# A new order of the opening and the attention on all engines of a gated cross-attention and LoRA-mixture kernel

## What was changed

The exponentials' sums go to two spare columns of the energies' PSUM bank instead of an SBUF tile, and what waited for the exponentials to reuse that bank waits for the reciprocals. VectorE takes the second tile's statistics between the first tile's maxima and normalizes the second tile in two pieces. GpSimd makes skip_w and the second deviation first and waits for the second normalization before its first division, and for xf of the second tile before a part of its low parts. ScalarE copies v, takes tanh earlier, copies the high parts of A later, and copies one transposed probability tile of the first tile; VectorE copies the first one of the second tile. xf of the second tile is centred wholly by VectorE, in two parts in place of three. The low part of A's group 1 goes from GpSimd to VectorE; of B, VectorE takes the first four chunks (it took the last two) and GpSimd the last four. TensorE gets 6 and 4 filler matmuls around the first skip product.

```diff
-    xf_parts = [[(0, 1), (2, 3)], [(0,), (1,), (2, 3)]]
-    ps_xt = [[bank[2], bank[4]], [bank[0], bank[1], bank[5]]]
+    xf_parts = [[(0, 1), (2, 3)], [(0, 1), (2, 3)]]
+    ps_xt = [[bank[2], bank[4]], [bank[0], bank[5]]]
...
             deviation_x(0)
+            scale_skip()
+            deviation_x(1)
+            pool.wait_ge(xn_made[1], 2)
             divide(0, 0)
-            scale_skip()
             divide(0, 1)
-            deviation_x(1)
             divide(0, 2)
             divide(0, 3)
-            low_a0(0)
             for q in range(CHUNKS - 1):
                 divide(1, q)
+            low_a0(0)
             pool.wait_ge(wr_hi_made, 1)
             nc.gpsimd.tensor_tensor(wr_hl[:, :, 1], wr_raw[:], wr_hl[:, :, 0].bitcast(F32), ALU.subtract).then_inc(wr_lo_made, 1)
+            pool.wait_ge(xf_made[1], 2)
             low_a0(1)
-            low_a(1)
             deviation_x1(0)
             deviation_x1(1)
             for g in range(2, GROUPS):
-                low_a(g)
-            for j in range(KR_CHUNKS - 2):
+                for s in range(2):
+                    low_a(g, s)
+            for j in range(KR_CHUNKS // 2, KR_CHUNKS):
                 low_b(j)
...
                     w = nc.scalar.activation(prob[t][:, q, b, :], ps_e[t][q][:, b * M:(b + 1) * M], ACT.Exp,
-                                             bias=minus_max[t][:, q, b:b + 1], accum_out=prob_sum[t][:, q, b:b + 1])
+                                             bias=minus_max[t][:, q, b:b + 1], accum_out=ps_e[t][q][:, 2 * M + b:2 * M + b + 1])
...
             exps(0, 0)
-            exps(0, 1)
             act.wait_ge(vs_in, 16)
             nc.scalar.activation(tanh_g[:], g_both, ACT.Tanh).then_inc(tanh_made, 1)
+            exps(0, 1)
             exps(0, 2)
             exps(0, 3)
+            act.wait_ge(tanh_made, 1)
+            act.wait_ge(v_made, 1)
+            nc.scalar.activation(v[:].rearrange("p t c -> p (t c)"), ps_v[:, 0:TILES * P], ACT.Copy,
+                                 scale=tanh_g[:, 0:1]).then_inc(v_copied, 1)
+            for q in range(CHUNKS):
+                exps(1, q)
+            copy_pt(0, 1)
             high_a0(0)
             high_a0(1)
-            split_a(1)
-            for q in range(CHUNKS):
-                exps(1, q)
             act.wait_ge(wr_in, 16)
             nc.scalar.activation(wr_hl[:, :, 0], wr_raw[:], ACT.Copy).then_inc(wr_hi_made, 1)
-            copy_pt(1, 0)
             copy_pt(1, 1)
             copy_pt(1, 2)
             center(0, 0)
             center(0, 1)
             high_xft(0, 0)
-            center(1, 2)
             high_xft(0, 1)
             high_xft(1, 0)
             high_xft(1, 1)
-            high_xft(1, 2)
+            split_a(1)
             square(0)
             square(1)
...
-                nc.vector.reciprocal(prob_rec[t][:, q, :], prob_sum[t][:, q, :]).then_inc(rec_made[t], 1)
+                nc.vector.reciprocal(prob_rec[t][:, q, :], ps_e[t][q][:, 2 * M:2 * M + 2]).then_inc(rec_made[t], 1)
...
             largest(0, 0)
             largest(0, 1)
+            statistics(1)
             largest(0, 2)
+            mean(1)
+            reciprocals(0, 0)
             largest(0, 3)
-            reciprocals(0, 0)
-            statistics(1)
+            normalize(1, slice(0, P))
+            normalize(1, slice(P, N))
             reciprocals(0, 1)
-            mean(1)
-            dve.wait_ge(v_made, 1)
-            dve.wait_ge(tanh_made, 1)
-            nc.vector.tensor_scalar(v[:].rearrange("p t c -> p (t c)"), ps_v[:, 0:TILES * P], tanh_g[:, 0:1], None, ALU.mult).then_inc(v_copied, 1)
             reciprocals(0, 2)
-            normalize(1)
             reciprocals(0, 3)
...
             reciprocals(1, 2)
-            copy_pt(0, 2, 3)
             reciprocals(1, 3)
             divide_last()
+            copy_pt(1, 0, 1)
             add_x_first()
...
             low_xft(1, 0)
             low_xft(1, 1)
-            low_xft(1, 2)
+            low_a1()
             copy_score_t()
...
             make_gates()
-            low_b_last()
+            low_b(0)
             multiply(0)
             multiply(1)
             low_hg(0)
+            low_b(1)
+            low_hg(1)
             multiply(2)
-            low_hg(1)
             multiply(3)
...
             value(0)
             value(1)
+            keep_busy(6, bank[7])
             skip(0, 0)
             skip(0, 1)
+            keep_busy(4, bank[3])
             for q in range(CHUNKS):
                 energies(1, q)
```

More of the change, by code:

```diff
@@ L93, in build_program @@
     prob = per_tile("prob", [P, CHUNKS, 2, M])
-    prob_sum = per_tile("prob_sum", [P, CHUNKS, 2])
     prob_rec = per_tile("prob_rec", [P, CHUNKS, 2])
@@ L175, in build_program @@
     a_lo_made = sem("a_lo_made")
-    last_b_lo_made = sem("last_b_lo_made")
+    first_b_lo_made = sem("first_b_lo_made")
+    a1_lo_made = sem("a1_lo_made")
     b_lo_made = sem("b_lo_made")
@@ L198, in build_program @@
     pt_copied = sems("pt_copied")
+    pt_copied_act = sems("pt_copied_act")
     squared = sems("squared")
@@ L285, in divide, with low_a @@
                                         ALU.mult).then_inc(norm_made[t], 1)
-            def low_a(g):
+            def low_a(g, s):
+                chunks = slice(s * HALVES, (s + 1) * HALVES)
                 pool.wait_ge(a_hi_made, g)
-                nc.gpsimd.tensor_tensor(a_lo[:, g], a_raw[:, g], a_hi[:, g].bitcast(F32), ALU.subtract).then_inc(a_lo_made, 1)
+                nc.gpsimd.tensor_tensor(a_lo[:, g, chunks], a_raw[:, g, chunks], a_hi[:, g, chunks].bitcast(F32), ALU.subtract).then_inc(a_lo_made, 1)
             def low_b(j):
-                pool.wait_ge(b_hi_made, j // 2 + 2)
+                pool.wait_ge(b_hi_made, j // 2 + 1)
                 nc.gpsimd.tensor_tensor(b_lo[:, j], b_raw[:, j], b_hi[:, j].bitcast(F32), ALU.subtract).then_inc(b_lo_made, 1)
@@ L355, in copy_pt @@
                 nc.scalar.activation(prob_t[t][:, first:last + 1].rearrange("p q b n -> p (q b n)"),
-                                     ps_pt[t][part][:, 0:(last - first + 1) * 2 * P], ACT.Copy).then_inc(pt_copied[t], 1)
+                                     ps_pt[t][part][:, 0:(last - first + 1) * 2 * P], ACT.Copy).then_inc(pt_copied_act[t], 1)
             def center(t, part):
                 cols = part_columns(t, part)
-                act.wait_ge(x1_made[t], 1 if t == 0 else 2)
+                act.wait_ge(x1_made[t], 1)
                 nc.scalar.activation(xf[t][:, cols], signed_x1[t][:, cols], ACT.Identity, bias=minus_x1_sum[t][:],
@@ L371, in square @@
                     act.wait_ge(xf_made[t], 2)
-                act.wait_ge(xf_by_act[t], 2 if t == 0 else 1)
+                else:
+                    act.wait_ge(xf_by_act[t], 2)
                 if t > 0:
@@ L428, in _ @@
             exp_scores(1)
-            split_b(3)
             split_b(0)
             split_b(1)
+            split_b(2)
+            split_b(3)
             copy_gates()
@@ L434, in _ @@
             high_hg(1)
-            split_b(2)
             high_hg(2)
@@ L514, in scale_gates @@
             def scale_gates(t):
+                if t == 0:
+                    dve.wait_ge(tanh_made, 1)
                 dve.wait_ge(ln2_step[t], 2)
@@ L571, in low_hg, with low_a1, low_b @@
                                         hgt_hi[:, own].rearrange("p j n -> p (j n)").bitcast(F32), ALU.subtract).then_inc(hgt_lo_made, 1)
[L573 to L576, removed]
+            def low_a1():
+                dve.wait_ge(a_hi_made, 1)
+                nc.vector.tensor_tensor(a_lo[:, 1], a_raw[:, 1], a_hi[:, 1].bitcast(F32), ALU.subtract).then_inc(a1_lo_made, 1)
+            def low_b(g):
+                own = slice(2 * g, 2 * g + 2)
+                dve.wait_ge(b_hi_made, g + 1)
+                nc.vector.tensor_tensor(b_lo[:, own], b_raw[:, own], b_hi[:, own].bitcast(F32), ALU.subtract).then_inc(first_b_lo_made, 1)
             def finish(t, n):
@@ L662, in energies @@
                 if q < 2:
-                    pe.wait_ge(xn_made[t], 2 if t == 0 and q > 0 else 1)
+                    pe.wait_ge(xn_made[t], q + 1)
                 if (t, q) == (0, 3):
@@ L667, in energies @@
                 if (t, q) in ((1, 2), (1, 3)):
-                    pe.wait_ge(exp_made[0], 1 if q == 2 else 3)
+                    pe.wait_ge(rec_made[0], 1 if q == 2 else 3)
                 nc.tensor.matmul(ps_e[t][q][:, 0:2 * M], xn[t][:, q * P:(q + 1) * P],
@@ L676, in skip @@
                 if (t, s) == (1, 0):
-                    pe.wait_ge(exp_made[1], 1)
+                    pe.wait_ge(rec_made[1], 1)
                 cols = slice(s * N // 2, (s + 1) * N // 2 + t * s)
@@ L689, in turn_prob @@
                     pe.wait_ge(v_copied, 1)
-                else:
-                    pe.wait_ge(pt_copied[0], min(part, 1) + 2)
+                elif part == 0:
+                    pe.wait_ge(pt_copied[0], 2)
+                elif part == 1:
```

(18 more changed lines are left out.)

## What the kernel has to compute

```python
def _L0_xattn_ref(pcd_up, pcd_down, Wq, Wk, Wv, Wskip):
    q = jnp.einsum('oc,bcn->bon', Wq, pcd_up)
    k = jnp.einsum('oc,bcm->bom', Wk, pcd_down)
    v = jnp.einsum('oc,bcm->bom', Wv, pcd_down)
    ...
    energy = jnp.einsum('bcn,bcm->bnm', q, k) / scale
    attention = jax.nn.softmax(energy, axis=-1)
    x = jnp.einsum('bnm,bcm->bcn', attention, v)
    skip = jnp.einsum('oc,bcn->bon', Wskip, pcd_up)
    return skip + x

def _L0_ffn_ref(x, A, B, Wr):
    K, TOPK, RANK = (64, 16, 16)
    ...
    scores = xf @ Wr.T
    top_vals, top_idx = jax.lax.top_k(scores, TOPK)
    gates = jax.nn.softmax(top_vals, axis=-1)
    G = jnp.zeros((N, K), xf.dtype).at[jnp.arange(N)[:, None], top_idx].set(gates)
    h = jnp.einsum('nd,krd->nkr', xf, A)
    out = jnp.einsum('nkr,kdr->nd', h * G[:, :, None], B)
    return (out * SCALING).reshape(*prefix, -1)

x = x + jnp.tanh(g_xattn[0]) * _L0_xattn_ref(_layernorm(x, axis=-1), ctx_1024, Wq, Wk, Wv, Wskip)
x = x + jnp.tanh(g_ffn[0]) * _L0_ffn_ref(_layernorm(x, axis=-1), A, B, Wr)
```

## Where the time went without the edit

| | before |
|---|---|
| time, median of 3 runs | 54.56 us (54.44 to 55.18) |
| time of the profiled execution | 54.59 us |
| its span, slowest core (core 2) | 52.7 us |
| spans of the eight cores | 50.3 to 52.7 us |
| mean granted TensorE clock, cores 1, 2 and 6 | 0.967, 0.968, 0.967 |
| mean granted TensorE clock, other cores | 0.995 to 1.000 |
| PE busy | 45.3 us (86%) |
| VectorE, ScalarE, GpSimd busy | 26.8, 25.7, 27.4 us |
| TensorE's share of the chain that ended last | 70% |
| data moved | 5.84 MB |

### Profiler output for the unedited kernel

How to read it: one execution, slowest core, us unless ns; L and a number is a source line. 1 busy time by engine, 2 the same in 40 slices (tenths; PEclk the granted TensorE clock), 3 DMA queues, 4 the chain that set the end, 5 groups by cost and what they waited for, 6 DMA issues and landing times.

```text
span 52.7 us, 1184 instructions; the slowest of 8 cores (50.3 to 52.7 us)
## 1 busy us (share of the span) xinstructions
PE 45.3 (86%) x341; PEld 40.5 (77%) x341; DVE 26.8 (51%) x85; ACT 25.7 (49%) x72; POOL 27.4 (52%) x35
## 2 busy tenths in 40 slices
PE   1999899708599999994999999999999999999900
PEld 1999698504477845663799999999999999999800
DVE  0303545992435793679803899918998105012030
ACT  0192081999619954784999299525954000000000
POOL 3400040099690489994078999999999600000000
PEclk9999999999755999999999999999999999999999
DMA  0399679999999995100000000000000000410202
GB/s 0 80 293 143 126 196 289 376 331 324 299 324 330 339 324 196 37 3 0 0 0 0 0 12 0 6 0 0 0 0 0 0 0 12 145 54 27 72 0 100
DMA packets 3030, 5.84 MB, mean 111 GB/s; under 512 B 336, under 2 KB 1872, under 8 KB 3024
## 3 DMA queue, kind: packets, MB, share of 16 engines
q1 hardware_dynamic: 2592, 5.38, 33.6%
q10 hardware_dynamic: 432, 0.39, 2.4%
HBM read 5.24 MB, written 0.52 MB: 110 GB/s over the span
## 4 chain that ended last, share of the span: by engine, by line
PE 70%; DVE 9%; DMA 8%; issue 4%; POOL 2%; ACTq 1%; DVEq 0%; POOLq 0%
DMA ctx_sb<-ctx 8%; PE bank L670 8%; PE bank L769 8%; PE bank L779 7%; PE bank L649 7%; PE bank L647 7%; PE bank L648 7%; PE bank L774 7%; PE bank L707 4%; PE bank L695 4%; DVE minus_max L462 2%; PE bank L809 2%; DVE xf L505 2%; PE bank L739 2%; PE bank L680 2%
## 5 line engine op out<-in xcount | busy, mean ns | idle before, releaser
L647 PE MATMUL bank<-b_hi,hgt_hi 128*128 128x256 f32 x32 | 9.0, 281 | 0.0
L648 PE MATMUL bank<-b_lo,hgt_hi 128*128 128x256 f32 x32 | 9.0, 281 | 0.0
L649 PE MATMUL bank<-b_hi,hgt_lo 128*128 128x256 f32 x32 | 9.0, 281 | 0.0
L294 POOL TENSOR_TENSOR b_lo<-b_raw,b_hi 128x512 fp32r<-128x512 f32 x6 | 8.6, 1460 | 0.0
L284 POOL TENSOR_TENSOR prob_n<-prob,prob_rec 128x256 f32<-128x256 f32 x7 | 4.3, 614 | 6.2 <-DVE prob_rec L474 6.2
L290 POOL TENSOR_TENSOR a_lo<-a_raw,a_hi 128x1024 fp32r<-128x1024 f32 x3 | 7.1, 2386 | 0.0
L348 ACT ACTIVATE prob<-bank,minus_max 128x128 f32<-128x128 f32 x16 | 5.7, 370 | 2.8 <-DVE minus_max L462 2.8
L800 PE MATMUL bank<-const-bfloat16-1.0 128*128 128x128 bf16 x57 | 5.8, 279 | 1.1 <-PEq L32 1.1
L670 PE MATMUL bank<-g_bd,xn 128*128 128x256 f32 x16 | 5.6, 511 | 0.9 <-DVE xn L458 0.9
L800 PEld LDWEIGHTS bank<-const-bfloat16-1.0 128*128 128x128 bf16 x57 | 5.3, 132 | 1.2 <-issue 1.1
L648 PEld LDWEIGHTS bank<-b_lo,hgt_hi 128*128 128x128 f32 x32 | 6.0, 189 | 0.0
(11 more groups left out here) (89 smaller groups left out, 79.7 us busy)
## 6 DMA issues: line engine op xcount, KB each, us to landing
b_raw<-b SPq DMA_DIRECT2D x4, 512.0 KB, 12.4
a_raw<-a SPq DMA_DIRECT2D x3, 512.0 KB, 9.9
a_raw<-a SPq DMA_DIRECT2D x2, 256.0 KB, 7.4
out<-result SPq DMA_DIRECT2D x4, 128.0 KB, 1.7
x_sb<-x ACTq DMA_DIRECT2D x2, 128.0 KB, 4.4
x_sb<-x SPq DMA_DIRECT2D x2, 128.0 KB, 4.9
vs_sb<-vs SPq DMA_DIRECT2D x1, 129.0 KB, 6.4
qk_sb<-qk SPq DMA_DIRECT2D x1, 128.0 KB, 2.7
```

Of the source, the lines that this page charges most:

```text
L294: nc.gpsimd.tensor_tensor(b_lo[:, j], b_raw[:, j], b_hi[:, j].bitcast(F32), ALU.subtract).then_inc(b_lo_made, 1)
L647: nc.tensor.matmul(dst, hi_l, hi_r, start=start, stop=False)
L648: nc.tensor.matmul(dst, hi_l, lo_r, start=False, stop=False)
L649: return nc.tensor.matmul(dst, lo_l, hi_r, start=False, stop=stop)
```

## Measured

Run time went down by 5.6%.

The changed kernel takes 52.09 us (median of 4 runs, 51.37 to 52.62) against 54.62 us for the kernel before on the same chip (median of 4 runs). The ratio is 0.944, with a 95% interval from 0.929 to 0.959. On the chip of the first four experiments cores 4 to 7 ran at a lowered mean clock (mostly 0.94 to 0.99) in every kernel, so counts by core are taken there from cores 0 to 3.

The account below looks back on a forecast made before the run. It took the start of TensorE's full stretch from the first hidden matmul, behind the second tile's attention chain, as the bound; the slowest core's 2.3 us off 54.56 gave 52.2 us, range 51.2 to 53.4 us.

Parts of the forecast that it names:

- 1.8 us in all: Ahead of the second tile's energies: earlier statistics about 0.4 us, earlier deviation 0.6 to 0.9, first 128 columns early about 0.4.
- Filler matmuls should also keep the clock up, 1.6 us: Second tile's energy matmuls on TensorE: fillers prevent half clock, 1.6 us gained on cores like core 2.
- The late xf, 0.5 us, since GpSimd now waits for it: Second tile's xf on VectorE: 1.19 us beside a busy GpSimd should become about 0.7 us, a gain of 0.5 us.
- What is added lies in slack: VectorE's added low parts of A and B, 1.37 us each, cost nothing; the last low hidden part comes later, near its need.
- ScalarE's copies of A cost 0.1 to 0.2 us: ScalarE's copies of A, placed before the last transposed probabilities, were to cost some 0.1 to 0.2 us.
- Core 2 would gain nearly 4 us, core 5 about 2.3 us, and the slowest core counts: Whole kernel: half-clock core 2 gains nearly 4 us, late full-clock core 5 about 2.3; the slowest core sets the time.
- The rival, half clock while TensorE waits for the later divisions (53.8 us): Second tile's attention: TensorE falls to half clock on some core, giving back 1.6 us; 53.8 us, no separate chance given.

Follow-up runs that it names:

- the first four experiments: Kernel before plus fillers: 55.36 us; changed kernel without fillers: 52.09; with VectorE's second low part of B moved ahead: 52.20; with the opening's old order: 54.83 us.

## Review

### Why the prediction was right in its number and wrong in several steps

**The main cause** of the 2.5 us is the order of VectorE and GpSimd around the second tile's normalization. Together with the split normalization it brings the second tile's energies from 6.05 to 4.31 us after the first tile's on a core at full clock, and with that TensorE stopped falling to half clock, where the eight energy matmuls took 3.4 to 3.7 us instead of 1.96. With the old order alone put back, fillers and all else kept, the second energies came 5.85 us after the first, the first hidden matmul 1.46 us later than in the changed kernel, the half clock returned on 2 of 16 core spans, and the kernel took 54.83 us beside 55.15 us for the kernel before on the chip of that run. So 1.54 us of the 1.74 us are the order; the rest of the change nearly cancels, 0.2 us of the split and 0.6 us of the faster xf against 0.8 us lost in the projections.

- **"1.8 us in all" from the earlier statistics, the earlier deviation and the split normalization:** the size came out, 1.74 us. The parts that the prediction gives for it (0.4, 0.6 to 0.9 and 0.4 us) add up to 1.4 to 1.7 us, though, and with the old order put back and the split normalization kept only 0.20 us were left. The chain is another one afterwards: the energies wait for skip_w and the skip product ahead of them on TensorE, with the normalized columns ready at nearly the same time. Core 5, from which the prediction took its rows, needed 6.59 us, because there the first energies themselves were slow, so it was not a pure case.
- **"Filler matmuls should also keep the clock up, 1.6 us":** the size was right (1.5 to 1.7 us), the cause was not. Without the fillers the changed kernel took 52.09 us, with no energy matmul at half clock in the profiled execution; with the fillers alone the kernel before took 55.36 us beside 55.15, and some cores still fell. What removed the half clock is the new order with its shorter wait: no core span at 0.97 or less of 128 with 4.3 to 4.6 us between the energies, 38 of 116 with 5.85 us or more. Before a fall, TensorE had been busy for 1.1 of 3.6 us (core 2 of before) or 2.14 of 3.9 us (old order, fillers in). But core 0 of before, busy for 1.24 of the same 3.6 us, did not fall, so what decides on a core is not settled.
- **"The late xf, 0.5 us, since GpSimd now waits for it":** the stage gained 0.77 us, and 0.15 us of that went in the copies of two chunks at once behind it. It was right that VectorE was held until GpSimd's subtraction ended (xf ended 0.08 us after it on three cores). The wait is not what ended it: with both of GpSimd's new waits taken out, xf still took 0.35 us per piece. The 2.36 us subtraction that used to stand there has moved to VectorE, and GpSimd's shorter one (1.28 us) is nearly over when xf begins.
- **"What is added lies in slack":** this step failed outright, priced at zero and worth 0.8 us. The prediction saw that the last low hidden part would come "near its need", and stopped there. VectorE's second low part of B takes 1.60 us in front of the second low hidden part (the values that the projections need, pair by pair), the later ones move with it, and TensorE waits: projections 12.35 instead of 11.55 us. Moved ahead of the gates it takes 2.31 us, since GpSimd's subtraction blocks it, and 0.5 us of the wait moves ahead of the first projection. So the cost is not its place alone; that it is the work on two engines that block each other is the likely reading, as leaving this part on GpSimd was not tried.
- **"ScalarE's copies of A cost 0.1 to 0.2 us":** the stretch to the last attention matmul grew by 0.23 us, near enough, though nothing isolates what in it. The term misses the larger point: with the copies put back ahead of the exponentials that stretch grew by a further 0.80 us and the kernel took 53.35 us. The move lets that much more of the earlier energies reach the hidden layer.
- **"Core 2 would gain nearly 4 us, core 5 about 2.3 us, and the slowest core counts":** a core like core 2 gained 3.47 us up to the hidden layer and, less 0.8 us in the projections, 2.7 us in all; a core at full clock 1.34 us; core 5, against the stages of the changed kernel, 1.87 us, 0.54 us of it because no core opened slowly there. The slowest spans of before were core 2 (52.7 us, half clock) and, close behind, core 5 (52.6 us, full clock and late); the slowest of after is a late core too (50.6 us on core 1, first energies at 8.50 us, on core 5 of before at 8.59 us). It was right that a late core decides. That 2.3 us came close to the measured 2.5 us is in good part luck: the sum missed the 0.8 us, counted core 5's slow first energies in, left its own 0.1 to 0.2 us for ScalarE out, and 54.56 less 2.3 is 52.26, not 52.2.
- **The rival, half clock while TensorE waits for the later divisions (53.8 us):** not seen; the lowest mean clock in the changed kernel was 0.993.

**Open:** slow openings also enter the time of the slowest core. Of the profiled cores, 3 of 24 in the kernels with the old order and none of 40 in the others took 1.70 us instead of 0.98 to 1.27 us for the fourteen filler matmuls ahead of the first energies. Nothing in the changed order stands ahead of those fillers, so this may be chance. On another chip the slowest core of the kernel before had a mean clock of 1.000 in four of seven executions, at spans of 52.6 to 52.8 us; there the half clock did not set the time, and what did is not known.

### What to carry to other kernels

Where one engine's operations form the chain to the next stage, put the ones that the chain needs ahead of work that has time, and clear the same stretch on every engine behind it: here 0.8 us of the early energies' gain hung on ScalarE's copies going too. An idle stretch on TensorE cost twice here, once as a wait (about 1.5 us) and on some cores once more as half clock in the stage behind it (1.5 to 1.7 us); ten fillers did not help, the shorter wait did. Work moved between VectorE and GpSimd is to be priced with both running, against the time at which its consumer needs what stands behind it.

### What the runs showed of the hardware that was not expected

- Two-input subtractions of VectorE and GpSimd stretch each other: 1.21 to 2.37 us for VectorE's 1,024 columns, 1.26 to 2.38 us for GpSimd's 512 over all the traces, and the longest times are those of an operation that began while, or just as, the other engine's was running. VectorE's low hidden parts, which read one operand from PSUM, kept their 0.68 to 0.69 us beside the same GpSimd operations.
- A blocked VectorE operation ended 0.08 to 0.09 us after GpSimd's in the trace, in a normalization as in xf, though alone it takes 0.27 to 0.35 us. GpSimd's recorded end is thus later than the moment at which it lets VectorE go.
- On a few cores TensorE's first energies were slow too: with only the ten fillers added to the kernel before, core 0 took 1.70 us for the 14 fillers ahead of them (0.98 us on the other seven) and 6.65 us from first to second energies, while the granted clock of that stretch read 1.00. The granted clock does not show every slow stretch; the matmul times do.
